# Two products exchanged in four units, and the transposes of one queue in another order, in a fused attention and FFN layer

**Profile.** How to read it: one execution, slowest core, us unless ns; L and a number is a source line. 1 busy time by engine, 2 the same in 40 slices (tenths; PEclk the granted TensorE clock), 3 DMA queues, 4 the chain that set the end, 5 groups by cost and what they waited for, 6 DMA issues and landing times.

```text
span 2492.0 us, 35928 instructions; the slowest of 8 cores (2488.9 to 2492.0 us)
## 1 busy us (share of the span) xinstructions
PE 2424.7 (97%) x11657; PEld 1130.0 (45%) x11875; DVE 1699.8 (68%) x2181; ACT 998.6 (40%) x1536; POOL 94.2 (4%) x161
## 2 busy tenths in 40 slices
PE   4999999999999999999999999999999999999998
PEld 2444444444444444444444444444444444444444
DVE  6767658757754688777665566686677447777775
ACT  5333457324444444442212234662344444444321
POOL 0000000000001100000000000000000110000000
PEclk9999999999999999999999999999999999999999
DMA  7444238452257554228762222665322862222575
GB/s 197 140 146 157 91 87 183 138 178 93 106 119 131 152 178 161 85 96 313 232 222 85 92 83 80 146 145 171 149 85 97 153 140 85 91 92 102 187 247 161
DMA packets 163523, 348.61 MB, mean 140 GB/s; under 512 B 90802, under 2 KB 123616, under 8 KB 132880
## 3 DMA queue, kind: packets, MB, share of 16 engines
q1 hardware_dynamic: 140640, 186.67, 24.9%
q0 software_dynamic: 22064, 155.45, 20.7%
q10 hardware_dynamic: 640, 4.19, 0.7%
HBM read 194.24 MB, written 61.87 MB: 103 GB/s over the span
## 4 chain that ended last, share of the span: by engine, by line
PE 93%; DMA 3%; issue 2%; DVE 1%; ACT 1%; SPq 0%; DVEq 0%; ACTq 0%
PE pq L704 48%; PE pb L704 43%; DMA xbuf<-x 1%; PE pb L780 1%; DMA vT_s<-Vb 1%; PE pq L803 1%; DMA raw<-wq 0%; DMA xpre<-x 0%; PE pb L818 0%; DMA X<-xop 0%; ACT xn_b L1408 0%; DVE snap L1006 0%; ACT attn L1378 0%; DVE snap L977 0%; PE pq L818 0%
## 5 line engine op out<-in xcount | busy, mean ns | idle before, releaser
L704 PE MATMUL pq<-X,wdf 128*128 128x512 bf16 x2824 | 640.5, 379 | 3.6 <-DMA X<-xop 0.6
L704 PE MATMUL pb<-X,wdf 128*128 128x512 bf16 x2504 | 571.3, 380 | 3.9 <-ACT snap L1272 0.8
L704 PEld LDWEIGHTS pq<-X,wdf 128*128 128x128 bf16 x2880 | 281.0, 98 | 336.8 <-issue 1.6
L704 PEld LDWEIGHTS pb<-X,wdf 128*128 128x128 bf16 x2560 | 247.9, 98 | 290.3 <-issue 4.5
L877 DVE TENSOR_TENSOR wdf<-raw 128x3072 bf16<-128x3072 bf16 (+2 forms) x184 | 341.6, 1856 | 21.2 <-DMA raw<-wq 9.5
L1232 ACT ACTIVATE raw<-raw,zp_t 128x1024 bf16<-128x1024 bf16 (+2 forms) x240 | 284.2, 1228 | 59.2 <-DVE wdf L856 59.1
L704 PE MATMUL pb<-X,raw 128*128 128x512 bf16 x1188 | 275.5, 379 | 2.0 <-ACT raw L1232 0.6
L856 DVE TENSOR_TENSOR wdf<-raw 128x2048 bf16<-128x2048 bf16 (+2 forms) x184 | 237.1, 1289 | 0.0
L704 PE MATMUL pq<-act,wdf 128*128 128x512 bf16 x1022 | 230.0, 379 | 1.8
L704 PE MATMUL pq<-X,raw 128*128 128x512 bf16 x936 | 218.1, 382 | 5.1 <-DVE X L1207 3.9
L914 DVE TENSOR_TENSOR snap<-snap,snap 128x512 f32<-128x512 f32 x184 | 127.0, 690 | 129.8 <-ACT snap L1284 124.8
(11 more groups left out here) (162 smaller groups left out, 2154.1 us busy)
## 6 DMA issues: line engine op xcount, KB each, us to landing
raw<-wg POOLq DMA_DIRECT2D x44, 1024.0 KB, 4.9
raw<-wu POOLq DMA_DIRECT2D x44, 1024.0 KB, 5.0
raw<-wd POOLq DMA_DIRECT2D x16, 1536.0 KB, 7.3
raw<-wd POOLq DMA_DIRECT2D x16, 1280.0 KB, 8.2
raw<-wq SPq DMA_DIRECT2D x16, 1024.0 KB, 6.0
raw<-wk SPq DMA_DIRECT2D x16, 1024.0 KB, 5.0
raw<-wv SPq DMA_DIRECT2D x16, 1024.0 KB, 5.1
raw<-wo SPq DMA_DIRECT2D x16, 1024.0 KB, 6.7
```

The costliest lines, as they stand in the source:

```text
L704: ins = e.matmul(bank_f(un) if bank is None else bank[banks(un)], weights(un, k, j), operand(un, name, j), start=(first and j == 0), stop= ...
```

**Timings so far.**

| what | before |
|---|---|
| time, median of 3 runs | 2497.88 us (2493.25 to 2767.34) |
| profiled execution: its time, span of its slowest core | 2494.24 us, 2492.0 us |
| spans of the eight cores in it | 2488.9 to 2492.0 us |
| PE (TensorE) busy | 2424.7 us, 97% |
| DVE (VectorE) busy | 1699.8 us, 68% |
| ACT (ScalarE) busy | 998.6 us, 40% |
| the chain that ended last, by engine | PE 93%, DMA 3%, issue 2%, DVE 1%, ACT 1% |
| PE waits for ACT at line 836 (the transposes of x, before the units) | 30.8 us in 8 waits |

**Computes.**

```python
xn = _layernorm(x, axis=-1)
x = x + attn(xn, Wq, Wk, Wv, Wo) + ffn(xn, wq_gate, s_gate, wq_up, s_up, wq_down, s_down)

# attn: 16 heads of 128; the softmax runs over the 16 heads of one token
q = apply_rope((x @ Wq.T).reshape(B, S, H, Dh))
k = apply_rope((x @ Wk.T).reshape(B, S, H, Dh))
v = (x @ Wv.T).reshape(B, S, H, Dh)
q = q.reshape(B, S, G, H // G, Dh).transpose(0, 1, 3, 2, 4).reshape(B, S, H, Dh)
probs = softmax(einsum('bshd,bstd->bsht', q, k) / sqrt(Dh), axis=-1)
attn = einsum('bsht,bstd->bshd', probs, v).reshape(B, S, H * Dh) @ Wo.T

# ffn: 8-bit weights with zero point 128 and a scale for each row
gate = silu(qlinear(xn, wq_gate, s_gate))
up = qlinear(xn, wq_up, s_up)
ffn = qlinear(gate * up, wq_down, s_down)
```

**Modification.** In the first unit of each down stage (`fa` and `fz` with op 0) the product of SA is now issued ahead of the product of SB; SA waits for the first step of the sums, SB for the second, at the last block of each. ScalarE's first copy of such a unit waits for two products instead of one. In SyncE's program the turn back of batches b, b + 1 is issued behind V's batch b + 6 instead of behind b + 5.

```diff
+    def first_down(un):
+        return un.kind in ("fa", "fz") and un.op == 0
+
...
             for b in range(NBAT):
                 if b + 4 < NBAT:
                     turn_v(c, b + 4)
+
+                if b % 2 == 0 and b >= 2:
+                    turn_back(c, b - 2)
                 if b == NBAT - 2:
                     load_raw(UNITS[base + WO0])
-                if b % 2 == 1:
-                    turn_back(c, b - 1)
+            turn_back(c, NBAT - 2)
             load_raw(UNITS[base + WO0 + 1])
...
-                    e.wait_ge(v_as, 3 * (22 * un.c + GOFF[un.g] + GP[un.g] - 1) + (2 if name != DAB else 3))
+                    e.wait_ge(v_as, 3 * (22 * un.c + GOFF[un.g] + GP[un.g] - 1) + {SA: 1, SB: 2, DAB: 3}[name])
...
+            if first_down(un):
+                wait_c(w)
+                e.wait_ge(a_ct, 2 * un.ct + 2)
+                product(un, BC, block, 3, SA, True, True)
             if w is not None:
                 wait_b(w)
...
-            if w is not None:
-                wait_c(w)
-            if un.ct >= 0:
-                e.wait_ge(a_ct, 2 * un.ct + 2)
-            product(un, BC, block, 3, SA, True, True)
+            if not first_down(un):
+                if w is not None:
+                    wait_c(w)
+                if un.ct >= 0:
+                    e.wait_ge(a_ct, 2 * un.ct + 2)
+                product(un, BC, block, 3, SA, True, True)
...
-            e.wait_ge(p_prod, 7 * u + 1)
+            e.wait_ge(p_prod, 7 * u + (2 if first_down(un) else 1))
```

**After the run.** Run time stayed within half a per cent, down by 0.33%.

The kernel takes 2487.05 us, median of 7 runs, against 2497.88 us before; the ratio is 0.9967 with a 95% interval of 0.9954 to 0.998. Both medians count some executions in which one die ran at a lower clock; the ratio is of the others alone, so the gain is read from it and not from the 10.8 us between the medians: a third of a per cent (2497.88 x 0.0033 = 8.2 us, 5 to 11.5 us by the interval). The forecast was 2490 us between 2483 and 2498. In the profiled executions the mean span of the eight cores falls from 2490.2 to 2481.3 us.

The account below looks back on a forecast made before the run. TensorE, busy 97% of the span, was taken to bound the kernel; 2497.9 us less 4.4 us (waits on the second sum) and 3.5 us (waits for V) gave 2490 us, between 2483 and 2498.

Parts of the forecast that it names:

- the first term: First unit of each down stage: TensorE's four waits on the last pair sums vanish, 4.4 us taken off.
- the second: Products with V, both halves: 3.5 of the 4.5 us that TensorE waits for transposed V are taken off.
- What bounds the kernel: Whole kernel: TensorE, busy 97% of the span; the change wins only its waits at the two places touched.
- nothing else on TensorE's path moves: Rest of TensorE's work: unchanged, so only 4.4 and 3.5 us count, together a third of a per cent.
- The wait on the second sum: First down units: the new first product needs only the earlier sum and covers the others; all 4.4 us won.
- ScalarE's later copy: First down units: ScalarE's first copy comes one product later, the third product lies before the bank's next use; nothing charged.
- The wait for V: Products with V: two waits, one in each half, 4.5 us in all; the new order saves 3.5 us.
- Why V was late: SyncE's queue, first half: 2.67 us on an output transpose delays the wanted V to 377.61; TensorE stands 1.29 us until 378.46.
- A later wait may take some back: Products with V: the next V still follows that output transpose, so only 3.5 of 4.5 us are counted.
- The way to a slower kernel: Attention output, eight quarters: output transposes 1.3 us later delay VectorE's sums, then TensorE; 2504 us, no separate chance given.

**Why the prediction was right.**

The main cause of the 8.9 us by which the mean span of the cores fell: TensorE, which bounds the kernel, lost two small stops. One was the wait on VectorE's second sum in the first unit of each down stage; the stretches that hold the four stages became 5.2 us shorter. The other was the wait for the seventh transposed batch of V in each half, with the lower clock that followed it in the second half; the two stretches of the products with V became 3.5 us shorter. The time fell by 8.2 us (2497.88 us at a ratio of 0.9967); the forecast was 7.9 us, to 2490 us. That the two agree so closely is partly luck: the first term was too small, and the second was right in size for reasons that it did not name.

- **What bounds the kernel.** The forecast read the gain from TensorE's waits alone, since TensorE is busy 97% of the span. That held in the main: both rows of waits went (4.4 us to none, and 4.3 to 0.3 us on the mean of the cores), and the time followed. But the list of waits left out what comes with a wait, and "nothing else on TensorE's path moves" did not hold: new waits came, and TensorE's clock changed, as told below.

- **The wait on the second sum.** It was put at its listed 4.4 us, all of it to be won. The mechanism was right, and the size was low by a fifth: the stretches with the down stages shrank by 2.5 + 2.7 = 5.2 us. In a kernel with plain copies in place of the DMA transposes, the two products exchanged but the first one still held to the second sum, the time was that of the kernel without the exchange (ratios 1.0107 and 1.0108 to the kernel before), and the wait of 1.31 us was back at the same matmul; with the wait dropped too it was gone, at a ratio of 1.0085. The listed wait is too small because it starts at the listed end of the last matmul. A matmul of this kind is listed with 379 ns, but twenty of them follow each other in 4.31 us, 215 ns each; where the stream breaks, the 164 ns that otherwise overlap are lost too. With 12 blocks the listed 0.88 us cost 1.06 us, which is close to these two added up (1.04 us). With 10 blocks the listed 1.31 us cost 1.59 us; another 0.1 us of it is that the second matmul behind the wait starts 0.32 us after the first and not 0.215. The Trainium skill, "TensorE: Matmul & The Clock Gate", section "Step-by-step: what each phase is for", says that the drain of one matmul overlaps the fill of the next, and that a single one can't hide its drain. These rows agree in kind. The four stops add up to 5.3 us; half a microsecond of it was lost again on the mean of the cores, to a new wait for weights in one unit of the first half's second down stage.

- **ScalarE's later copy was charged with nothing.** That held: in the first down units no wait of TensorE on a copy of ScalarE appeared.

- **The wait for V.** 3.5 of 4.5 us were counted, and the products with V took 3.5 us less over both halves (0.4 and 3.1). The size came out by luck. On the mean of the cores 4.0 us of waits for V went, 1.6 us of new waits for ScalarE's normalized output came, and 1.4 us more went that the forecast had put at nothing: in the second half, behind the wait of 2.0 to 3.6 us, TensorE's granted clock had fallen to 0.50 on six of the eight cores, and three steps of the products with V that take 5.86 us at the full clock took 7.54 us on five of them and 8.55 us on the sixth. With the change the clock no longer falls there. These three make 3.8 us; where the last 0.3 us are is not shown.

- **Why V was late.** This step was wrong. The forecast took the V that TensorE waited for until 378.46 us in the first half to be the one that the queue began at 377.61, behind an output transpose of 2.67 us. Counting the batches shows that it was the seventh of the half, begun at 372.22, behind the *first* output transpose; for that one the queue had stood 4.2 us, until ScalarE had normalized the second batch. That V then took about 6 us to land in the first half and 8 us in the second, where GpSimd had issued a load of 1 MB about half a microsecond ahead of it (at 371.76 us before 372.22, and at 1584.13 us before 1584.65). After the change the seventh V goes out ahead of the load and lands in 2.4 us. In a kernel with plain copies and the old order, where only that load was made to wait, the seventh product no longer waited and a later one did, and the products with V gained 1.1 us; with the new order alone they gained 3.0 us. So the order works by taking V out of the load's way, which the forecast did not see.

- **"A later wait may take some back."** It did. The eighth V is waited for on two cores in the second half (0.9 and 1.4 us), and the products with V now wait 1.6 us on the mean for the normalized output, which the wait for V had covered.

- **The way to a slower kernel** was that VectorE's sums of the attention output would wait for the later output transposes, 8 x 1.3 us. It did not happen: VectorE shows no wait for the landing of an output transpose in the traces before or after.

What stays open: the two parts were measured apart only with copies in place of the DMA transposes. There the exchange of the products alone shortened the stretches with the down stages by 5.5 us, with 1.7 us between two runs that should agree, and the new order alone shortened those with the products of V by 3.0 us; that the sum is near the 8.7 us of the two kinds of stretches with the transposes is the evidence that they stand for them. The first turn back of each half was not moved alone; that the other moves gave nothing is argued from the traces, in which V is waited for before the change at the seventh batch only.

**What to carry to other kernels.**

On an engine that is busy nearly all the time, begin with the list of its waits, and take each as a little more than it says: here a broken stream of matmuls also lost the overlap of its last one (0.88 us listed, 1.06 us lost; 1.31 us listed, 1.59 us lost), and behind the longer waits TensorE's clock fell on six of the eight cores. Then look for what will be waited for next once the wait is gone; here 1.6 us of new waits came in one place and half a microsecond in another. When several operands become ready one after the other, begin with the first that is ready, and check that the exchange really drops the wait: with the wait kept, the exchange won nothing. In this kernel's DMA queue, an issue whose wait was not yet met held back a transfer that was ready, for 4.2 us; and ask which large transfer of another queue is about to start, because half a microsecond decided between 2.4 and 8 us of landing. Before a difference between two rows of a trace is used, check that no matmul record is missing between them: one such gap made 1.06 us look like 1.27 us.

**What the runs showed of the hardware that was not expected.**

- On SyncE's queue the issue itself has a price: a plain load takes 0.33 us, a DMA transpose 1.2 us, and a copy of half a batch of V in pieces of 256 bytes 0.65 us. With three such pieces for a batch, two batches of V and one of output took 6 us of the queue against 3.9 us of TensorE's work, and the kernel took 2528.62 us instead of 2497.37 us with two pieces.
- A wait of a few microseconds can cost more than itself: in the second half before, behind waits of 2.0 to 3.6 us, TensorE's granted clock fell to 0.50 on six of eight cores, and the next three steps took 7.54 to 8.55 us in place of 5.86 us. On two cores with waits of 2.2 us it did not fall, and the 40 slices of the page do not show it.
- Plain copies of the same bytes on the same queue took the kernel as long as the DMA transposes do here, in two pieces for a batch: ratio 1.0008 (0.9996 to 1.0019) to the kernel before, with the same two waits for V.
